# Turning the order of value copy and score product on the sampled slots of a cross-attention stage

## The chip, the cores and the metric

The kernel runs on one core of one Trainium2 chip. The metric is the device time of one execution in microseconds (us), measured on that core; lower is better.

## The reference

The program is one decoder layer over x (4 batches, 1024 tokens, 256 features) in float32: a causal self-attention with rotary positions, a cross-attention that samples its keys and values, and a quantised feed-forward network, each followed by a residual and a layer norm. The change lies in the cross-attention. For each of 16 heads of 16 features, each token computes five places in a context of 77 tokens (offsets projected from the token, plus a reference point), and reads keys and values there by linear interpolation between two neighbours:

```
i0 = floor(ix);  i1 = i0 + 1;  dx = ix - i0
sk = 0.5 * ((1 - dx) * K[i0] + dx * K[i1])       # five places for each token and head
sv = 0.5 * ((1 - dx) * V[i0] + dx * V[i1])
scores = einsum('bhqd,bhqkd->bhqk', q / sqrt(16), sk)
attn = softmax(scores)                           # over the five places
ctx = einsum('bhqk,bhqkd->bhqd', attn, sv)
out = ctx @ Wo.T + bo
```

## The kernel before, in words

The kernel is three blocks in a row: `attention`, `cross_attention` and `feed_forward`. In each, every engine has its own program, written out by hand, and the engines meet at semaphores. An engine carries out its program in order, so a wait holds up all that stands behind it.

`cross_attention` goes over 4 batches of 16 heads. Numbered through, the heads are n = 0 to 63, b is the batch and h the head in it. A head has four units u, each of two tiles of 128 tokens. The gather is a matmul with a one-hot matrix: TensorE spreads the row of positions over the partitions (`broadcast`, L1858, into one of two broadcast buffers of two PSUM banks), ScalarE turns it into a one-hot matrix (`make_onehot`, L2030, one for each of the five places), and TensorE multiplies it with the table of keys and values in three bfloat16 pieces (`sample`, L1877, 30 matmuls for each unit). The table holds, for each context token, key and value and their differences to the neighbour.

The result of a unit lies in a slot of two PSUM banks. There are two slots, `sam`, and they take turns. The left part of a slot, `0:W`, has the sampled keys, the part `W:2 * W` the sampled values. Two readers empty it. ScalarE copies the values to the tile `vs` (`copy_values`, L2037). VectorE multiplies the keys with the queries into the tile `prod` (`multiply`, L2183), and sums the products one unit later (`reduce_`, L2190).

The order of things on each engine, for unit u of head n:

- TensorE: the broadcasts of the next head that `AHEAD[u]` names (two for u = 0, one each for u = 1, 2, 3), then perhaps a rider, then the sample. A broadcast waits until the one-hot two broadcasts back is made. The first sample of a head waits for all five one-hots of that head.
- ScalarE: the one-hots of the next head that `AHEAD[u]` names, then the rider's copy if it has one, then the value copy; in unit 2 of every fourth head also the exponentials (L2044).
- VectorE: the reading of a rider if it has one, the multiplication, parts of the softmax of the four heads before (scores L2207 and L2208 in unit 0 of the first head of a round, their maximum in unit 1, weights in unit 0 of the second head), and in units 1 and 3 of the third and fourth heads of a round a `gather` (L2252) that sums weighted values of the round before into `ctx2`.
- GpSimd: weighting the values (L2454 and L2457) once the weights are there, computing the positions of the next batch, adding biases, normalising.

A round is four heads. The first value copy of a round waits until the gathers of the round but one before are done (semaphore `s_c2`), since it writes into their buffer.

A rider is a small job of another kind, carried out in the free end of the slot of a unit (`seat`): transposing the tokens of the next batch ("x1T", heads 0 and 1), projecting offsets ("off", 2 and 3), keys and values ("kv", 5 and 6), queries ("q", 9 to 11), transposing positions ("i0", 14 and 15), transposing the context of the batch before ("cT", 2 to 4) and projecting its output ("out", 5 to 8). "x1T", "q", "i0" and "cT" are copied out by ScalarE, "kv", "off" and "out" are read by VectorE. `RIDERS_AT` gives head and unit of each. In the last batch only "cT" and "out" riders remain. The "cT" riders in head 4 transpose the second half of the features, and so wait for the gather at the end of head 3.

The two readers of a slot are in a fixed sequence. Before the change:

```
act.wait_ge(s_sam, ...)    # ScalarE: sample done -> rider copy, value copy, then_inc(s_vc)
dve.wait_ge(s_vc, ...)     # VectorE: value copy done -> read rider, multiply, then_inc(s_prod)
pe.wait_ge(s_prod, ...)    # TensorE: multiplied -> the slot is free (wait_slot)
```

Of the kernel before, what the change touches and what calls it, by code (L numbers as in the profile page):

```python
# [1426 lines left out]
UNITS = TT // 2  # L1427
# [266 lines left out]
def cross_attention(nc, dram, y, psum, hidden, opening, rest, signals):  # L1694

    ctx = ExitStack()
    with ctx:
# [125 lines left out]
        def _(pe):  # L1823
            def wait_slot(kind, b, i):

                k = place[kind, b, i] - 2
                if k < 0:
                    return
                for kind, b, i in order[k]:
                    if kind == "s":  # L1830
                        pe.wait_ge(s_prod, UNITS * b + i + 1)
                    elif kind == "x1T":
                        pe.wait_ge(s_x1Tc, count(kind, b, i))
                    elif kind == "kv":
                        pe.wait_ge(s_kvr, count(kind, b, i))
                    elif kind == "off":
                        pe.wait_ge(s_offr, count(kind, b, i))
                    elif kind == "q":
                        pe.wait_ge(s_qc, RIDERS["q"] * (b - 1) + i + 1)
                    elif kind == "i0":  # L1840
                        pe.wait_ge(s_i0T, count(kind, b, i))
                    elif kind == "cT":
                        pe.wait_ge(s_c2T, count(kind, b, i))
                    else:
                        pe.wait_ge(s_done, count(kind, b, i))
# [161 lines left out]
                        unit(*rider)  # L2007
                    sample(n, u)
            pe.wait_ge(s_oh, NK * HEADS_ALL)
            pe.wait_ge(s_prod, UNITS * HEADS_ALL)  # L2010
            pe.wait_ge(s_c2T, count("cT", LATE, TILE_PAIRS - 1))
            for t in range(len(early)):
                late_out(t, 0)
# [7 lines left out]
        def _(act):  # L2021
            A = nc.scalar

            def make_onehot(n, k):

                m = NK * n + k
                if k == 0 and n >= 2:
                    act.wait_ge(s_sam, UNITS * (n - 1))
                act.wait_ge(s_bc, m + 1)
                A.activation(onehot[:, n % 2, k, :], bc[m % 2], ACT.Relu).then_inc(s_oh, 1)  # L2030

            def copy_values(n, u):
                r, j = divmod(n, HG)
                if j == 0 and u == 0 and r >= 2:
                    act.wait_ge(s_c2, r - 1)
                act.wait_ge(s_sam, UNITS * n + u + 1)
                A.activation(vs[:, r % 2, j, 2 * u:2 * u + 2, :], slot("s", n, u)[:, :, W:2 * W], ACT.Copy)\  # L2037
                 .then_inc(s_vc, 1)

# [37 lines left out]
            for n in range(HEADS_ALL):  # L2077
                b, h = divmod(n, H)
                r, j = divmod(n, HG)
                for u in range(UNITS):  # L2080
                    if n + 1 < HEADS_ALL:
                        for k in AHEAD[u]:
                            make_onehot(n + 1, k)
                    rider = rider_at(b, h, u)
                    if rider:
                        act.wait_ge(s_sam, UNITS * n + u + 1)
                        copy_unit(*rider)
                    copy_values(n, u)
                    if u == EXPS_AT and j == SOFT_AT and r:
                        exps(r - 1)  # L2090
                    if u == EXPS_AT and n == HEADS_ALL - LAST:
                        exps(ROUNDS - 1)
# [5 lines left out]
        def _(dve):  # L2098
# [75 lines left out]
            def multiply(n, u):  # L2174
                b, h = divmod(n, H)
                m = UNITS * n + u
                if h == 0 and u == 0:
                    dve.wait_ge(s_qb, BIAS_PARTS * (b + 1))
                dve.wait_ge(s_vc, m + 1)
                if m >= 2:  # L2180
                    dve.wait_ge(s_red, m - 1)
                qh = q[b % 2][:, 2 * u:2 * u + 2, h * HD:(h + 1) * HD].unsqueeze(2)
# [104 lines left out]
            for n in range(HEADS_ALL):  # L2287
                b, h = divmod(n, H)
                r, j = divmod(n, HG)
                for u in range(UNITS):  # L2290
                    rider = rider_at(b, h, u)
                    if rider:
                        dve.wait_ge(s_vc, UNITS * n + u + 1)
                        read_unit(*rider)
                    multiply(n, u)
                    x = ROUNDS - 1 if n >= HEADS_ALL - LAST else r - 1
# [760 lines left out]
```

## Time and profile before

| | |
|---|---|
| median of 3 runs | 2028.45 us (2028.06 to 2029.52) |
| the profiled execution | 2028.06 us, span in the trace 2026.2 us |
| TensorE matmul | 1826.8 us busy, 90% of the span |
| VectorE | 1507.5 us, 74% |
| GpSimd | 1486.9 us, 73% |
| ScalarE | 1321.9 us, 65% |
| cross-attention stage | about 1366 to 1870 us of the span |

An engine is busy while it works on an instruction; waits and the issue of DMAs don't count. The ends of matmuls are modelled. The span is measured from the first to the last instruction, and the execution's own time lies 1.9 us above it.

### The profile page before, as it was taken

What the parts mean: (1) busy time and instruction counts of PE and PEld (TensorE: products, weight loads), DVE (VectorE), ACT (ScalarE), POOL (GpSimd) and SP (SyncE); (2) the same over time, 40 slices, a digit from 0 to 9 for tenths busy, and PEclk for the clock granted to TensorE, in tenths of its full rate; (3) what the DMA queues carried; (4) which work ended last, traced back from release to release, by engine and by line L of the source; (5) the groups of instructions that cost most, each with busy time, mean ns of one, the idle gap of its engine ahead of it and who ended that gap; (6) DMA issues with size and microseconds to landing.
All of it is one profiled execution on the core that took longest, in us unless ns stands there. A gap on an engine that the chain in (4) does not pass through costs nothing. (4 is left out here: it accounts for less than half of the span.)

```text
span 2026.2 us, 43254 instructions
## 1 busy us (share of the span) xinstructions
PE 1826.8 (90%) x17206; PEld 1112.2 (55%) x17210; DVE 1507.5 (74%) x2145; ACT 1321.9 (65%) x1803; POOL 1486.9 (73%) x1117
## 2 busy tenths in 40 slices
PE   6979999999999999999999999889999999897476
PEld 3545555455545554554555555447777778676233
DVE  6756868779678778787886886636777777779787
ACT  4546656656566566666665656658797887986387
POOL 0757869778778697696787887565988889849357
PEclk8989999999999999999999999899999999998697
DMA  7022042031131320321312215010000000000002
GB/s 236 29 53 69 17 105 69 17 83 47 40 79 28 84 69 17 85 66 40 74 43 53 69 27 152 12 34 3 14 3 8 3 2 3 2 3 2 2 1 83
DMA packets 57735, 92.38 MB, mean 46 GB/s; under 512 B 25536, under 2 KB 35776, under 8 KB 53568
## 3 DMA queue, kind: packets, MB, share of 16 engines
q1 hardware_dynamic: 48320, 89.36, 16.9%
q8 instruction: 137, 2.24, 0.5%
q10 hardware_dynamic: 9216, 0.27, 0.2%
q14 instruction: 62, 0.51, 0.1%
HBM read 51.33 MB, written 4.46 MB: 28 GB/s over the span
## 5 line engine op out<-in xcount | busy, mean ns | idle before, releaser
L1350 POOL TENSOR_TENSOR acc<-acc,probs 128x1024 f32<-128x1024 f32 (+3 forms) x320 | 585.3, 1829 | 113.4 <-ACT probs L863 83.3
L863 ACT ACTIVATE probs<-psum 128x1024 f32<-128x1024 f32 (+3 forms) x384 | 290.6, 811 | 166.7 <-PE psum L604 166.7
L807 ACT ACTIVATE chunks<-psum 128x1024 bf16<-128x1024 f32 x288 | 281.9, 1026 | 130.1 <-PE psum L563 84.6
L2030 ACT ACTIVATE onehot<-psum 128x1024 bf16<-128x1024 f32 x320 | 327.7, 1054 | 2.7 <-PE psum L1858 2.6
L1078 DVE TENSOR_REDUCE lows<-chunks 128x2 f32<-128x1024 bf16 (+1 forms) x224 | 266.9, 1218 | 76.4 <-ACT chunks L807 66.5
L1877 PE MATMUL psum<-pieces,onehot 128*128 128x64 bf16 x7680 | 277.1, 196 | 14.4 <-DVE prod L2183 14.0
L1877 PEld LDWEIGHTS psum<-pieces,onehot 128*128 128x128 bf16 x7680 | 259.8, 100 | 45.4 <-issue 21.2
L1329 POOL TENSOR_SCALAR_AFFINE_SELECT probs<-probs 128x256 f32<-128x256 f32 x256 | 149.8, 603 | 138.8 <-ACT probs L863 138.7
L596 PE MATMUL psum<-operands 64*128 64x512 f32 (+3 forms) x1056 | 213.9, 517 | 14.5 <-ACT chunks L807 12.0
L1012 DVE SCALAR_TENSOR_TENSOR turned<-staged,bqk,rot 128x512 f32<-128x512 f32 x128 | 160.1, 1290 | 64.0 <-ACT staged L845 64.0
L2454 POOL TENSOR_TENSOR vs<-vs,wgt 128x1280 f32<-128x1280 f32 x63 | 149.5, 2373 | 67.8 <-DVE wgt L2231 67.5
L2183 DVE TENSOR_TENSOR prod<-psum,xq 128x320 f32<-128x320 f32 x256 | 125.0, 488 | 96.9 <-ACT vs L2037 91.8
L1072 DVE TENSOR_TENSOR chunks<-chunks,later 128x512 bf16<-128x512 bf16 (+1 forms) x160 | 130.0, 813 | 84.9 <-ACT chunks L807 84.9
L620 PE MATMUL psum<-probs,first_vals 128*64 128x512 f32 (+3 forms) x768 | 148.9, 505 | 8.7 <-ACT probs L863 3.6
L620 PE MATMUL psum<-probs,vals 128*64 128x512 f32 (+3 forms) x768 | 147.8, 502 | 7.6 <-POOL probs L1329 7.6
L2037 ACT ACTIVATE vs<-psum 128x320 f32<-128x320 f32 x256 | 118.8, 464 | 51.0 <-PE psum L1877 42.6
L845 ACT ACTIVATE staged<-psum 128x1024 f32<-128x1024 f32 x64 | 65.6, 1024 | 125.1 <-PE psum L510 107.3
L1016 DVE SCALAR_TENSOR_TENSOR staged<-staged,bqk,rot 128x512 f32<-128x512 f32 x128 | 143.2, 1158 | 2.3
L596 PEld LDWEIGHTS psum<-operands 64*128 64x128 f32 x1056 | 89.8, 188 | 98.5 <-issue 49.7
L1858 PE MATMUL psum<-i0T,near 32*128 32x512 bf16 x640 | 122.3, 394 | 12.7 <-ACT onehot L2030 7.6
L1347 POOL COPY acc<-probs 128x1024 f32<-128x1024 f32 x64 | 69.9, 1092 | 77.7 <-ACT probs L863 77.7
L1366 POOL TENSOR_TENSOR turned<-turned,staged 128x512 f32<-128x512 f32 x60 | 96.8, 1613 | 30.1 <-DVE staged L1016 30.1
(277 smaller groups left out, 3675.1 us busy)
## 6 DMA issues: line engine op xcount, KB each, us to landing
operands<-turned SPq DMA_DIRECT2D x84, 256.0 KB, 5.0
rden<-inverse_rows SPq DMA_DIRECT2D x64, 256.0 KB, 3.8
last_operands<-turned SPq DMA_DIRECT2D x40, 256.0 KB, 5.0
raw<-in_wqk SPq DMA_DIRECT2D x30, 256.0 KB, 4.4
y<-in_x SPq DMA_DIRECT2D x1, 4096.0 KB, 17.5
wo<-in_wo SPq DMA_DIRECT2D x16, 256.0 KB, 2.6
out<-res SPq DMA_DIRECT2D x16, 256.0 KB, 2.1
raw<-in_wv SPq DMA_DIRECT2D x15, 256.0 KB, 4.3
```

Of the source, the lines that this page charges most:

```text
L596: nc.tensor.matmul(dst[:, hh, 0:width], ops[n % OBUF][rows, 1, kt * P:(kt + 1) * P].bitcast(F32), ops[n % OBUF][rows, 0, a:a + width].bitc ...
L620: last = nc.tensor.matmul(obank[rows, hf, a - hf * BANK:BANK], vals[i % 2][:, kt, 2 * p + hh, :], probs[u % PBUF][:, hh, 0:width], start=k ...
L807: nc.scalar.activation(chunks[k % MBUF][:, :, :], slot("max", n, c)[:, :, :], ACT.Copy, scale=-1.0)\
L863: nc.scalar.activation(probs[u % PBUF][:, :, 0:width], slot("s", n, u)[:, :, 0:width], ACT.Exp, scale=1.0 / D ** 0.5).then_inc(s_exp, 1)
L1012: V.scalar_tensor_tensor(out=dst, in0=x, scalar=b, in1=table[:, tok], op0=ALU.add, op1=ALU.mult)\
L1016: V.scalar_tensor_tensor(out=x, in0=x, scalar=b, in1=table[:, tok], op0=ALU.add, op1=ALU.mult)\
L1078: V.tensor_reduce(lows[:, :, place_of[0]:place_of[-1] + 1:step], src[:, :, 0:len(parts) * width].rearrange("p h (k q) -> p h k q", q=width ...
L1329: G.affine_select(block, block, [[0, 2], [1, P]], ALU.is_ge, 0.0, base=0, channel_multiplier=-1)\
L1350: G.tensor_tensor(dst, dst, src, ALU.add).then_inc(s_acc, 1)
L1877: last = nc.tensor.matmul(out, onehot[:, n % 2, k, tok:tok + P], pieces[b % 2][p][:, h, :, :].rearrange("p (s c) d -> p s (c d)", s=2), st ...
L2030: A.activation(onehot[:, n % 2, k, :], bc[m % 2], ACT.Relu).then_inc(s_oh, 1)
L2454: G.tensor_tensor(v, v, w.broadcast_to([P, TT * NK * 2, HD]), ALU.mult).then_inc(s_wm, 1)
```

## The change

It turns the sequence of the two readers of a slot. VectorE now waits for the sample (`s_sam`), for its riders as well as for the multiplication. ScalarE's value copy waits for the multiplication (`s_prod`), and TensorE takes a slot again once the value copy is done (`s_vc`). On ScalarE the value copy now stands ahead of the rider's copy; that copy's own wait for the sample goes, since the value copy ahead of it is later than the sample. No instruction that computes is added or removed.

```diff
@@ wait_slot (TensorE)
                     if kind == "s":
-                        pe.wait_ge(s_prod, UNITS * b + i + 1)
+                        pe.wait_ge(s_vc, UNITS * b + i + 1)
@@ behind the last sample (TensorE)
             pe.wait_ge(s_oh, NK * HEADS_ALL)
-            pe.wait_ge(s_prod, UNITS * HEADS_ALL)
+            pe.wait_ge(s_vc, UNITS * HEADS_ALL)
@@ copy_values (ScalarE)
-                act.wait_ge(s_sam, UNITS * n + u + 1)
+                act.wait_ge(s_prod, UNITS * n + u + 1)
@@ loop over the units (ScalarE)
+                    copy_values(n, u)
                     rider = rider_at(b, h, u)
                     if rider:
-                        act.wait_ge(s_sam, UNITS * n + u + 1)
                         copy_unit(*rider)
-                    copy_values(n, u)
@@ multiply (VectorE)
-                dve.wait_ge(s_vc, m + 1)
+                dve.wait_ge(s_sam, m + 1)
@@ loop over the units (VectorE)
                     if rider:
-                        dve.wait_ge(s_vc, UNITS * n + u + 1)
+                        dve.wait_ge(s_sam, UNITS * n + u + 1)
                         read_unit(*rider)
```

## Rows read from the trace of the kernel before

**Rows 1.** The page, busy us of each engine, share of the span, instructions.
```profile
PE 1826.8 (90%) x17206; PEld 1112.2 (55%) x17210; DVE 1507.5 (74%) x2145; ACT 1321.9 (65%) x1803; POOL 1486.9 (73%) x1117
```

**Rows 2.** Stretches: the whole stage and its second batch; length, busy us, clock.
```profile
1366.00:1870.00 504.00, 462.86 (x9124) 369.75 (x9122) 380.81 (x833) 415.80 (x673) 405.65 (x243) 0.97 0.02 4
...
1491.90:1622.90 131.00, 122.41 (x2341) 98.22 (x2338) 96.70 (x214) 107.73 (x176) 114.56 (x70) 0.96 0.02 5
```

**Rows 3.** Groups by line, 1366 to 1870 us: busy us, mean ns, idle before.
```profile
L2030 ACT ACTIVATE onehot<-psum 128x1024 bf16<-128x1024 f32 x313 | 321.2, 1055 | 0.3 <-PE psum L1858 0.2
L2037 ACT ACTIVATE vs<-psum 128x320 f32<-128x320 f32 x256 | 118.8, 464 | 51.0 <-PE psum L1877 42.6 <-DVE ctx L2252 8.1
...
L2183 DVE TENSOR_TENSOR prod<-psum,xq 128x320 f32<-128x320 f32 x256 | 125.0, 488 | 96.9 <-ACT vs L2037 91.8 <-issue 0.2
...
L2208 DVE TENSOR_TENSOR soft<-soft,sc 128x160 f32<-128x160 f32 (+1 forms) x16 | 11.8, 736 | 0.5
```

**Rows 4.** Waits, 1366 to 1870 us: us in total, times, longest.
```profile
DVE prod L2183 <- ACT vs L2037: 91.8, 113, 7.9
POOL vs L2454 <- DVE wgt L2231: 65.4, 12, 14.9
ACT vs L2037 <- PE psum L1877: 42.6, 52, 2.1
...
PEld psum L1858 <- ACT onehot L2030: 18.7, 42, 1.1
PEld psum L1877 <- DVE prod L2183: 18.6, 29, 1.5
```

**Rows 5.** Instructions in order, batch 1, heads 10 and 11: start, us, what.
```profile
1580.69 1.04 PE L1877 MATMUL psum<-pieces,onehot 128*128 128x64 bf16 x30
...
1581.77 0.38 ACT L2056 ACTIVATE xq<-psum 128x256 f32<-128x256 f32 x1 [0.66 <-PE psum L1877]
...
1581.98 1.05 PE L1877 MATMUL psum<-pieces,onehot 128*128 128x64 bf16 x30
1582.05 0.43 ACT L2037 ACTIVATE vs<-psum 128x320 f32<-128x320 f32 x1
1582.36 1.03 ACT L2030 ACTIVATE onehot<-psum 128x1024 bf16<-128x1024 f32 x1
1582.57 0.49 DVE L2183 TENSOR_TENSOR prod<-psum,xq 128x320 f32<-128x320 f32 x1 [0.21 <-ACT vs L2037]
...
1583.44 0.09 PEld L1858 LDWEIGHTS psum<-i0T,near 32*128 32x128 bf16 x2 [0.39 <-ACT onehot L2030]
...
1583.77 1.16 PE L1921 MATMUL psum<-xwq,x1T 128*128 128x128 f32 x8
```

**Rows 6.** Instructions in order, batch 1, head 6, unit 1.
```profile
1546.41 0.44 ACT L2037 ACTIVATE vs<-psum 128x320 f32<-128x320 f32 x1 [0.93 <-PE psum L1877]
...
1547.23 0.48 DVE L2183 TENSOR_TENSOR prod<-psum,xq 128x320 f32<-128x320 f32 x1
```

**Rows 7.** Instructions in order, batch 1, end of head 3.
```profile
1514.29 1.04 PE L1877 MATMUL psum<-pieces,onehot 128*128 128x64 bf16 x30
...
1516.16 0.49 DVE L2183 TENSOR_TENSOR prod<-psum,xq 128x320 f32<-128x320 f32 x1 [0.93 <-ACT vs L2037]
...
1523.08 0.69 PE L1942 MATMUL psum<-xident,ctx 128*128 128x128 f32 x2 [3.41 <-DVE ctx L2252]
...
1523.57 1.81 PE L1877 MATMUL psum<-pieces,onehot 128*128 128x64 bf16 x30
```

**Rows 8.** Instructions in order, batch 1, head 12.
```profile
1595.74 0.45 ACT L2037 ACTIVATE vs<-psum 128x320 f32<-128x320 f32 x1
...
1596.19 1.28 DVE L2208 TENSOR_TENSOR soft<-soft,sc 128x160 f32<-128x160 f32 x1
...
1597.40 0.48 DVE L2183 TENSOR_TENSOR prod<-psum,xq 128x320 f32<-128x320 f32 x1
...
1598.82 0.34 ACT L2044 ACTIVATE soft<-soft 128x160 f32<-128x160 f32 x1 [1.39 <-DVE soft L2216]
```

## The prediction

> **What bounds the kernel now.** I read the page's busy shares first [rows 1]: TensorE 90%, VectorE 74%, ScalarE 65%, GpSimd 73%. No engine is full, so an average decides nothing. The edit touches only the cross-attention stage, so I cut that stage out with the table of stretches [rows 2]: 504 us, of which TensorE is busy 463, ScalarE 416, GpSimd 406, VectorE 381. It holds 64 heads of four units, so 504 / 64 = 7.9 us a head, against 463 / 64 = 7.2 of TensorE work. The stage is a chain of small handovers close to TensorE's pace. What lies before and after it is not edited, and the printed chain that ended last lies wholly behind the stage, so it says nothing here.
>
> The grouped lines give the costs of the parts [rows 3]: a one-hot (O) 1055 ns, a value copy (V) 464, a multiply (M) 488. The waits then show who is late for whom [rows 4]. VectorE waits 91.8 us for value copies, which is the largest wait and the one that the edit removes. TensorE waits much less: 18.7 us at the broadcast for a one-hot (two broadcast buffers), 18.6 us at a sample for a multiply (two slots); a matmul row has its own part beside its weight row's. A VectorE wait is worth something only where TensorE or ScalarE later waits for VectorE.
>
> **What the edit does.** It removes no instruction and adds none. 256 times, the order after a sample (S) turns from S, V, M, slot free into S, M, V, slot free. The loop of a slot has the same three members, so by itself it costs nothing: 1.04 + 0.46 + 0.49 = 2.0 us, against 2 units of at least 1.24 us each. That is the case for no change. What does change is the phase: M moves ahead by about V, V back by about M. So VectorE's other work (scores, gathers) may start 0.44 us earlier or more, and everything queued on ScalarE behind V starts later: the next one-hot, the exponentials, the copies of riders. Their waiters are the next broadcasts on TensorE, the next head's first sample (it needs all five one-hots), and VectorE's weights. GpSimd, which also waits for the copies, mostly waits longer for the weights (65.4 us [rows 4]), so a copy late by 0.5 us is hidden there; without that cover it would cost 0.5 us a round, 8 us over 16 rounds. No DMA is issued behind a moved step.
>
> **Heads 9 to 11, with query riders.** Follow [rows 5]. The third sample runs 1580.69 to 1581.73. ScalarE then does the rider copy at 1581.77, V at 1582.05 and the fifth one-hot at 1582.36, done at 1583.39. TensorE meanwhile does the fourth sample from 1581.98 and the first broadcast of the next head; its second broadcast waits 0.39 us for exactly this one-hot and starts at 1583.44. The path is already tight. Afterwards it reads: S ends 1581.73, M 1581.78 to 1582.27, V from 1582.30, rider copy 0.31 later, one-hot about 0.28 after that, done near 1583.9. The broadcast starts near 1583.95, 0.5 us late, and the query rider behind it at 1583.77 is as late. Nothing covers it. Three heads in three batches: 9 x 0.5 = **+4.5 us**.
>
> **Head 8, with an output rider in the third unit.** VectorE now reads the rider (0.42 us) and multiplies before V. The path to the one-hot grows by up to 0.42 + 0.54; VectorE comes there somewhat earlier and the fourth unit has no rider to cover it. I take 0.5 of the 0.96: 4 x 0.5 = **+2 us** (bounds 0 and 3.8).
>
> **Heads 5 to 7, key, value and output riders.** A full rider stands in most units. In [rows 6] ScalarE sits idle 0.93 us before V until the sample ends. V moves from 1546.41 to about 1547.3, behind the reading and M; the idle time takes it, and the one-hot behind it is needed a whole unit of 2.28 us later. **0 us** for 12 heads. Without this cover each head would pay 0.9 us, 11 us in all.
>
> **Heads paced by ScalarE** (short riders or none): heads 0, 1, 2, 4 and 12 to 15 of the first three batches, and 0 to 4 and 9 to 15 of the last, 36 in all. In many units M is ready long before ScalarE is done with its one-hot, and V pays nothing. V pays where VectorE is late. Head 12 in [rows 8] shows it: V at 1595.74, but M only at 1597.40, because the scores take VectorE's time. Before, ScalarE went on with the next one-hot and V. Now V must stand behind the M that ends at 1597.88, minus some 0.8 us that VectorE gained by starting earlier. That would be a loss of about 1.4, but ScalarE stood idle there anyway for 1.39 us before the exponentials at 1598.82. Replaying the stretch, I get the last one-hot 0.5 us late, of which a part is caught up. Likewise I get 0.4 for head 1, where the weights hold up M, 0.35 for head 13 and 0.15 for heads 14, 15 and 0 together, as the early gather pays there. Between nothing and the full 0.54 (M and two handovers of some 0.03) I take 0.25: 36 x 0.25 = **+9 us** (bounds 0 and 19.4).
>
> **Where the earlier M pays.** At the end of head 3, TensorE waits for VectorE's last gather, 3.41 us before the transpose at 1523.08 [rows 7]. VectorE runs without a gap into that gather from the M at 1516.16, before which it waited 0.93 us for V. The sample had ended at 1514.29 + 1.04 = 1515.33, so M can start 0.75 us earlier, and so can the transpose. Three batches have that transposition: 3 x 0.75 = **-2.2 us**. At the other ends of rounds the first V waits for a gather already, then for a reduction and M behind it too; gain and loss are about equal, so 0.
>
> The riders' copies behind V are within the terms above. The tail, from the last sample on, is VectorE's and GpSimd's; V is not on its path: 0.
>
> **The sum.** 4.5 + 2 + 0 + 9 - 2.2 = +13.3 us. The profiled execution took 2028.06 us, with 2026.2 as its span; the median is 2028.45, 0.4 above. 2028.06 + 13.3 = 2041.4 us.
>
> A lock is a further term. The scores' second step takes 736 ns on average [rows 3] and 1.28 us beside GpSimd's work in head 12 [rows 8]. If all 16 took 1.28, that would be 8.7 us more on VectorE; all of them vanishing would free 11.8. I take no change, as the neighbours on GpSimd hardly move. The Trainium skill (SBUF — State Buffer, SBUF: two separate sides) says of the port pair that the two engines share that a VectorE operation with two SBUF inputs is fully blocked while a GpSimd operation that reads SBUF holds it. By that rule the phase of VectorE against GpSimd matters and the sum would move within 13.3 - 11.8 and 13.3 + 8.7, by the row as taken it stays 13.3; the stretched 1.28 us is in line with the rule.
>
> **Rivals.** (B) Faster: the early multiply wins. Place: round ends and score heads. VectorE has 91.8 us of waits for V; if they become a lead of 0.75 us at each of the 16 round ends, 12 us go, and the tight one-hot path takes back 6.5 (heads 8 to 11): 2022.5 us. It decides if ScalarE's wait for M in the paced heads averages near 0. For it: the 3.41 us wait. Against: in such heads ScalarE, not VectorE, sets the pace. The Trainium skill (Perfetto Trace Analysis, Optimization Strategy) says to find what blocks an engine's gaps and make it start sooner; applied to VectorE's gaps this is rival B, but the trace has TensorE as the fullest engine, and its slot is freed no sooner than before.
>
> (C) No change: the loop is only turned, two slots and ScalarE's slack take the shift: heads 8 to 11 lose less than read, 2028. For it: equal loop lengths. Against: the 0.39 us wait in [rows 5], which leaves no slack.
>
> (D) The clock. After the 3.41 us wait the next sample took 1.81 us instead of 1.04 [rows 7], at the lower of the clock's two levels; the stage's granted clock is 0.97 [rows 2]. If the new waits of 0.9 us instead of 0.39 bring one such slow sample for each of about 16 heads, 16 x 0.77 = 12 us: 2053.7. Against: the 0.39 us waits are followed by normal matmuls. The Trainium skill (TensorE: Matmul & The Clock Gate, A second HAM failure mode) describes short idles between groups of matmuls that make the clock fall again and again; by it rival D would come true, and the slow sample in the rows behind a long wait speaks for the fall though not for short waits.
>
> (E) Full price everywhere: 64 x 0.54 = 35 us, 2063, if no head's slack covers V's wait. [Rows 6] speak against it.
>
> **How the numbers follow.** Forecast 0.60, B 0.10, C 0.12, D 0.10, E 0.08. The forecast's own range, from the bounds of the 36 heads and head 8, is +2.3 to +24.5: 2030.4 to 2052.6. For 8 in 10 I add C and D: 2026 to 2056; B and E stay out. A measurement of this kernel tells about 0.2% (4 us) from no change. Faster: B, 0.10. Within: most of C, 0.11. Slower: 0.79.
>
> **What would show it.** VectorE's wait for value copies goes from 91.8 us to almost nothing, and ScalarE waits for the multiply instead, some 40 to 90 us. TensorE's wait at the broadcast for one-hots rises from 18.7 by 5 to 15 us (heads 8 to 11: 0.9 us each instead of 0.39). Samples wait for the value copy instead of the multiply. Query units stay 2.28 us; key and output heads keep their length. The wait before the first transpose of head 4 falls from 3.41 to about 2.7. The second batch, 131 us [rows 2], becomes about 134. The stages before and after keep their length. I am wrong if the broadcast wait doesn't rise, if ScalarE's waits for the multiply fall where it had been idle anyway, or if VectorE's lead reaches the round ends.

## The result and the profile after

The kernel after the change takes 2061.27 us (median of 4 executions, 2056.59 to 2063.22), the kernel before beside it 2028.26 us (4 executions, 2026.48 to 2029.52). The ratio is 1.0155, 95% interval 1.0140 to 1.0172. That is 33 us slower, where 13.3 us were forecast; 2061.3 lies above the range of 2026 to 2056.

The profiled execution took 2058.7 us with a span of 2056.6, 30.4 above the span before; the readings of this trace are of that one execution. The page's first part, as in [rows 1], shows the same work in a longer span:

```profile
PE 1832.1 (89%) x17210; PEld 1117.3 (54%) x17210; DVE 1509.4 (73%) x2145; ACT 1324.4 (64%) x1803; POOL 1490.9 (72%) x1117
```

The stretches answer to [rows 2]: length, busy us of PE, PEld, VectorE, ScalarE and GpSimd, clock, DMA share and GB/s. The first line is the part ahead of the stage, the second the second batch of the stage, the third the whole stage, from the first value copy (V) to the end of the last. The fourth is that stage in the kernel before.

```profile
0.00:1362.00 1362.00, 1266.12 (x7580) 691.78 (x7581) 1004.24 (x1090) 811.54 (x992) 999.39 (x787) 0.98 0.25 63
...
1499.20:1638.50 139.30, 124.00 (x2343) 99.52 (x2340) 98.78 (x213) 108.53 (x176) 112.98 (x69) 0.95 0.02 5
...
1363.93:1901.98 538.05, 472.02 (x9112) 376.63 (x9111) 385.21 (x833) 418.52 (x673) 405.60 (x243) 0.95 0.02 4
```
```profile
1366.79:1868.81 502.02, 461.94 (x9114) 369.18 (x9112) 379.72 (x831) 415.52 (x673) 404.54 (x242) 0.97 0.02 4
```

The second batch grew from 131.0 to 139.3 us with 1.6 us more of TensorE's busy time in it. The four batches, each from its first V to that of the next, grew by 10.2, 8.3, 8.8 and, over the 15 heads up to the last, 8.7 us: 36 in all. (The stage began 2.9 us earlier than before, and what follows the first V of the last head was 2.7 us shorter: 36.0 - 2.9 - 2.7 = 30.4. The part ahead is not edited, and over all the kernels below the stage begins anywhere from 1361.6 to 1371.9.)

The stage's 36 us have two parts. TensorE stood idle 66.0 us where it was 40.1, so 26 more, and it was busy 10 us more, although the edit adds it no work. Those 10 are the clock: over the stage it is granted 0.95 where it was 0.97, and the trace has TensorE at the lower of its two levels, half the full speed, for 52.5 us of the stage, in 12 stretches, where it was 33.2 us, in 7. Half of the 19.3 us between them is 9.7 us of work held back. The waits of the stage answer to [rows 4]: us in total, times, longest.

```profile
ACT vs L2037 <- DVE prod L2182: 119.3, 133, 2.8
DVE prod L2182 <- PE psum L1877: 102.2, 110, 7.1
...
PEld psum L1858 <- ACT onehot L2030: 70.0, 61, 2.1
...
PEld psum L1877 <- ACT vs L2037: 7.1, 13, 1.3
```

ScalarE now waits 119.3 us for the multiply (M). VectorE's 91.8 us of waits for value copies are gone by name only: M waits 102.2 us for the sample instead. Samples wait less than before, 7.1 against 18.6. What grew is TensorE's wait for the one-hot (O) at the broadcast: 18.7 to 70.0 on the weight row. In the stage before, none of these waits was 1.2 us or longer; now 23 are, and they hold 38.1 us.

Following the first V of each head through both traces gives how much longer each head became:

```
head                 batch 0   batch 1   batch 2   batch 3    sum    forecast
0                     -0.3       0.1       0.1       0.0     -0.1
1                      1.0       1.1       1.1       0.1      3.1
2                      0.7       0.5       0.5       0.8      2.5
3                     -0.1      -1.1      -1.1      -0.7     -3.0    -2.2 (batches 1 to 3)
4                      1.8       2.2       2.3       3.0      9.3
5, 6                   0.2       1.3       1.1       2.1      4.7     0
7                      1.3       0.6       1.8       2.4      6.1     0
8                      1.0       0.4       0.5       0.0      1.9    +2
9 to 11                1.0       1.0       1.0      -0.1      3.0    +4.5 (3 batches)
12                     0.7       0.9       1.1       0.3      3.0
13                     2.2       0.8      -0.4       0.1      2.7
14, 15                 0.7       0.8       0.6       0.7      2.8
```

The heads forecast as paced by ScalarE (the same 36) come to 22.5 us, not 9. Heads 4 and 7 alone hold 15.4. Here is head 4 of batch 1, instructions in order:

```profile
1536.29 1.04 PE L1877 MATMUL psum<-pieces,onehot 128*128 128x64 bf16 x30
1536.34 1.54 POOL L2371 TENSOR_TENSOR dx<-off 128x640 f32<-128x640 f32 x1
1536.44 1.63 DVE L2215 TENSOR_TENSOR soft<-soft,smax 128x160 f32<-128x160 f32 x1
...
1538.59 0.49 DVE L2182 TENSOR_TENSOR prod<-psum,xq 128x320 f32<-128x320 f32 x1
1539.12 0.44 ACT L2037 ACTIVATE vs<-psum 128x320 f32<-128x320 f32 x1 [1.28 <-DVE prod L2182]
...
1539.72 0.34 ACT L2044 ACTIVATE soft<-soft 128x160 f32<-128x160 f32 x1
1539.94 1.03 ACT L2030 ACTIVATE onehot<-psum 128x1024 bf16<-128x1024 f32 x1
...
1541.02 0.09 PEld L1858 LDWEIGHTS psum<-i0T,near 32*128 32x128 bf16 x2 [2.10 <-ACT onehot L2030]
```

The third sample ends at 1537.33, but M comes only at 1538.59: VectorE is inside its softmax part. V, the rider's copy and the exponentials line up behind M, the fifth one-hot stands behind all three, and the next head's second broadcast waits 2.10 us. In batch 0 the subtraction L2215 was not stretched (0.33 us); there the scores in unit 0 (1.69 and 0.86 us) made M late. In batch 3 M was late nowhere, 0.1 us behind its sample in each of head 4's units, and yet the head lost 3.0 us. There it is the clock. The first two rows below are the one-hot wait and the second sample, the third is the third sample, and the last line is the stretch around them, with 0.50 granted:

```profile
1803.13 0.10 PEld L1858 LDWEIGHTS psum<-i0T,near 32*128 32x128 bf16 x2 [1.13 <-ACT onehot L2030]
...
1806.57 1.81 PE L1877 MATMUL psum<-pieces,onehot 128*128 128x64 bf16 x30
...
1809.33 1.81 PE L1877 MATMUL psum<-pieces,onehot 128*128 128x64 bf16 x30
```
```profile
1805.60:1812.40 6.80, 6.80 (x79) 5.13 (x79) 3.37 (x9) 3.90 (x9) 0.00 (x0) 0.50 0.01 2
```

Before, the four samples of this head took 1.04 us each. Head 7 of batch 1, where statistics and a gather make the burst:

```profile
1565.36 1.39 DVE L2107 BATCH_NORM_STATS2 stats<-y 128x6 f32<-128x256 f32 x4
1566.28 1.04 PE L1877 MATMUL psum<-pieces,onehot 128*128 128x64 bf16 x30
...
1567.05 1.27 DVE L2251 TENSOR_REDUCE ctx<-vs 128x128 f32<-128x640 f32 x1
1568.24 0.41 DVE L2130 TENSOR_TENSOR y<-psum,y 128x256 f32<-128x256 f32 x1
1568.58 0.48 DVE L2182 TENSOR_TENSOR prod<-psum,xq 128x320 f32<-128x320 f32 x1
1569.09 0.44 ACT L2037 ACTIVATE vs<-psum 128x320 f32<-128x320 f32 x1 [1.76 <-DVE prod L2182]
1569.42 1.02 ACT L2030 ACTIVATE onehot<-psum 128x1024 bf16<-128x1024 f32 x1
1570.49 0.10 PEld L1858 LDWEIGHTS psum<-i0T,near 32*128 32x128 bf16 x2 [1.85 <-ACT onehot L2030]
```

### The profile page after: what moved, and what is told of

Read it like the earlier page. It is cut to its first block and busy times, and to the rows that moved or that the text cites. A ratio compares the mean times of both kernels' runs of the same rounds, so it can differ in the third digit from the quotient of the medians.

```text
span 2056.6 us, 43182 instructions
## 1 busy us (share of the span) xinstructions
PE 1832.1 (89%) x17210; PEld 1117.3 (54%) x17210; DVE 1509.4 (73%) x2145; ACT 1324.4 (64%) x1803; POOL 1490.9 (72%) x1117
## 3 DMA queue, kind: packets, MB, share of 16 engines
q8 instruction: 137, 2.24, 0.4%
## 5 line engine op out<-in xcount | busy, mean ns | idle before, releaser
L2030 ACT ACTIVATE onehot<-psum 128x1024 bf16<-128x1024 f32 x320 | 322.7, 1038 | 2.7 <-PE psum L1858 2.7
L1877 PE MATMUL psum<-pieces,onehot 128*128 128x64 bf16 x7680 | 281.7, 197 | 7.3 <-ACT vs L2037 3.9
L1877 PEld LDWEIGHTS psum<-pieces,onehot 128*128 128x128 bf16 x7680 | 264.2, 101 | 37.3 <-issue 22.1
L1012 DVE SCALAR_TENSOR_TENSOR turned<-staged,bqk,rot 128x512 f32<-128x512 f32 x128 | 157.9, 1273 | 63.3 <-ACT staged L845 63.3
L2182 DVE TENSOR_TENSOR prod<-psum,xq 128x320 f32<-128x320 f32 x256 | 124.9, 488 | 107.9 <-PE psum L1877 102.2
L2037 ACT ACTIVATE vs<-psum 128x320 f32<-128x320 f32 x256 | 113.6, 444 | 121.2 <-DVE prod L2182 119.3
L1858 PE MATMUL psum<-i0T,near 32*128 32x512 bf16 x640 | 128.1, 401 | 58.1 <-ACT onehot L2030 54.9
```

Of the source, the lines that this page charges most:

```text
L1012: V.scalar_tensor_tensor(out=dst, in0=x, scalar=b, in1=table[:, tok], op0=ALU.add, op1=ALU.mult)\
L1877: last = nc.tensor.matmul(out, onehot[:, n % 2, k, tok:tok + P], pieces[b % 2][p][:, h, :, :].rearrange("p (s c) d -> p s (c d)", s=2), st ...
```

## The experiments

Three theories are named in the expectations. **T1**: the loss runs over the fifth one-hot, which stands behind unit 2's V. **T2**: each turned unit costs about the same. **T3**, formed after the eighth run: VectorE's bursts hold up the multiply, and since the change ScalarE's queue, with the one-hots in it, hangs on that. Each run was timed beside the kernel before on the same chip (medians 2027.2 to 2028.8); ratios are to it, with 95% intervals. Where waits are shown they are those of the profiled execution: us in total, times, longest. The line numbers of a kernel shift with its edit; one-hot, V and M are named in each row.

### The order turned in some units only

```diff
+def turned(n, u):
+    return u == 2          # the second kernel: u != 2
...
-                        pe.wait_ge(s_vc, UNITS * b + i + 1)
+                        pe.wait_ge(s_vc if turned(b, i) else s_prod, UNITS * b + i + 1)
...
-                act.wait_ge(s_prod, UNITS * n + u + 1)
+                act.wait_ge(s_prod if turned(n, u) else s_sam, UNITS * n + u + 1)
...
-                dve.wait_ge(s_sam, m + 1)
+                dve.wait_ge(s_sam if turned(n, u) else s_vc, m + 1)
```

Riders follow the order of their unit. Expected of the kernel with only unit 2 turned:

> The order is turned in the third unit (u = 2) of every head only; units 0, 1 and 3 keep the order of before. Theory T1 (the loss runs over the fifth one-hot: its only forerunner on ScalarE is unit 2's value copy, and the second broadcast of the next head waits for it): one quarter of the turned units carries most of the loss, +18 to +30 us against before, and the broadcast's wait for one-hots stays near the 70 us of the changed kernel, above 50. Rival T2 (each turned unit costs the same, some 33 / 4): +8 us, wait near 30 us.

Measured: 2108.94 us (2106.60 to 2110.76), ratio 1.0392 (1.0377 to 1.0408), 80 us slower. Expected of all units but unit 2:

> The order is turned in units 0, 1 and 3, unit 2 keeps the order of before: its value copy waits for the sample alone. T1: +0 to +10 us against before, and the broadcast's wait for one-hots near the 18.7 us of before, below 35. T2: +25 us, wait above 50 us.

Measured: 2044.09 us (2040.51 to 2045.87), ratio 1.0071 (1.0056 to 1.0087), 15 us slower. Waits of the kernel with only unit 2 turned:

```profile
DVE prod L2193 <- ACT vs L2043: 165.3, 123, 8.1
ACT vs L2043 <- DVE prod L2193: 115.0, 64, 4.5
...
PEld psum L1863 <- ACT onehot L2036: 92.5, 65, 2.7
```

For unit 2 alone T2 said 8 us and T1 18 to 30: both fall by size, T2 the further. VectorE waits for V in three units and ScalarE for M in the fourth: a chain through both queues, in which unit 2's M stands behind unit 1's M, which still hangs on unit 1's V. Unit 2's V starts 1.54 us behind the end of its sample on average, where it is 1.19 with all units turned and 0.25 before. Of 79 us that the stage grew, TensorE's busy time has 27, at a granted clock of 0.92, and its idle time 52; why these are so large stays open. All units but unit 2 cost 15 us, between T1's 0 to 10 and T2's 25, and the one-hot wait is 59.0 us, where T1 had said below 35. So part of the loss does not need unit 2's turn. The two runs don't add up (80 + 15 against 33), so the edit can't be priced unit by unit.

### Unit 2's value copy behind the fifth one-hot

The kernel after, with one thing moved: unit 2's V and rider copy stand behind unit 3's one-hot on ScalarE (the exponentials stay ahead of it). Then the same move in the order of before.

```diff
-                    copy_values(n, u)
...
+                    empty += [(n, u)]
+                    while empty and (u not in (2,) or empty[0] != (n, u)):
+                        m, v = empty.pop(0)
+                        copy_values(m, v)
...
```

The rider's copy, not shown, follows its V. In the order of before the loop is `for v in [[0], [1], [], [2, 3]][u]`, with the rider's copy ahead of V.

> All units turned as in the changed kernel, but on ScalarE unit 2's value copy (and rider copy) stands behind the fifth one-hot instead of ahead of it. T1: the one-hot no longer waits for the multiply, so most of the loss is gone: 2028 to 2042 us, broadcast's wait for one-hots below 20 us, while samples may wait more for value copies. T2 (or a loss from the multiply's or the slot's wait as such): stays within 5 us of the changed kernel, 2056 to 2063 us.

Measured: 2023.75 us (2015.51 to 2027.19, 7 executions), ratio 0.9966 (0.9947 to 0.9984). That is faster than both kernels, and below what either theory had said; the one-hot wait, 26.3 us in the stage, is above T1's 20. The same move on the kernel before:

> The kernel before, its order of readers kept, with only the move of e3: on ScalarE unit 2's value and rider copies stand behind the fifth one-hot. T1 says that the wait at the broadcast (18.7 us) goes nearly away, and that unit 2's multiply, which here hangs on the copy, comes about 1 us later; the slot is needed only 2 units on. If the move alone is the gain of e3, this is as fast as e3 or faster: 2018 to 2025 us. If the early multiply is part of it (T1 with VectorE's lead at the round ends worth something), it is slower than e3: 2026 to 2034 us.

Measured: 2055.71 us (2050.11 to 2058.88), ratio 1.0129 (1.0110 to 1.0149). Waits of the first:

```profile
ACT vs L2037 <- DVE prod L2188: 65.0, 96, 2.0
...
PEld psum L1858 <- ACT onehot L2030: 26.3, 51, 1.3
```

and of the second:

```profile
PE psum L1877 <- DVE prod L2184: 25.5, 39, 1.8
...
PEld psum L1858 <- ACT onehot L2030: 7.3, 9, 1.3
```

With the one-hot ahead of the late copy, the loss is gone and 5 us are gained on top: the loss can be undone at this one place in ScalarE's queue, which shows that it reaches TensorE by way of the one-hot. TensorE's idle time in the stage is 39.7 us, that of before (40.1); the gain on top lies in its busy time, 454.2 against 461.9. In the order of before the same move costs 28 us, where the expectation had 6 at most, although it takes the one-hot wait down to 7.3. There M hangs on V, so unit 2's M starts 2.24 us behind its sample instead of 1.35, and the samples wait 25.5 us on the matmul row for M instead of 14.0. The early multiply is what lets V be late.

### Other ways around the fifth one-hot

The fifth broadcast and one-hot one unit earlier (`AHEAD = [[0, 1], [2], [3, 4], []]`), on the kernel after:

> The changed kernel with the fifth one-hot and its broadcast moved a unit ahead (units make 2, 1, 2, 0 one-hots instead of 2, 1, 1, 1), so that it hangs on unit 1's value copy and not on unit 2's. T1: the wait at the next head's broadcasts falls to below 30 us, but the fifth broadcast now waits for the third one-hot behind unit 0's copy, so not all comes back: 2032 to 2050 us. T2: 2056 to 2063 us, as no value copy's wait has gone.

Measured: 2035.53 us (2033.54 to 2040.14), ratio 1.0033 (1.0020 to 1.0045): 26 of the 33 us come back. The wait did not fall below 30 us as expected (67.8 us in the stage), but it is in more and shorter pieces: 12 of 1.2 us or longer with 15.6 us, not 23 with 38.1. TensorE's idle time in the stage is hardly less either, 64.1 us against 66.0. In the profiled execution, what came back is busy time, 445.7 us against 472.0, at a granted clock of 0.99 instead of 0.95: 13.8 us at the lower level instead of 52.5, which by the same reckoning is 19 us of work. The copies of every unit behind the next unit's one-hots:

> All units turned as in the changed kernel, and on ScalarE every unit's value and rider copy stands behind the next unit's one-hots. T1: no one-hot hangs on its own unit's multiply any more, the broadcast's wait for one-hots falls below the 31 us of e3, ScalarE's wait for multiplies from 65 us to below 30; but the last unit's copy stands behind two one-hots and frees its slot late, so samples wait for value copies, 20 us or more: 2015 to 2035 us. T2: no better than e3, as the copy and slot waits remain: 2030 us or more.

Measured: 2029.94 us (2026.30 to 2033.25, 11 executions), ratio 1.0007 (0.9998 to 1.0016). The copy ahead of a one-hot is now a unit older, TensorE waits 1.0 us for one-hots in the stage, and the time is that of before. The slots are now what is short: samples wait 28.2 us for V, against 7.1.

### A fixed delay on ScalarE

The kernel before, with one more ScalarE instruction in every head, which copies a constant into a tile that nobody reads, behind V in unit 2, and then in unit 0:

```diff
+                if u == 2:
+                    A.activation(spare[:, :, :], ident[:, :].unsqueeze(1).broadcast_to([P, 3, P]), ACT.Copy)
```

> The kernel before with one extra ScalarE instruction of about 0.5 us (a copy of the identity to a tile that nobody reads) behind unit 2's value copy, so ahead of the fifth one-hot; the order of the readers stays. It measures the price of that one-hot's lateness by itself. T1: +20 to +33 us (64 heads by 0.3 to 0.5). T2, by which the order of the readers costs and not the lateness of the one-hot: +0 to +12 us, about the same as e8.

Measured: 2036.43 us (2034.99 to 2041.28), ratio 1.0046 (1.0031 to 1.0061).

> As e7, but the extra instruction stands behind unit 0's value copy, so ahead of the third one-hot. Its broadcast slot is needed two broadcasts later. T1: only the heads that ScalarE paces pay, +5 to +16 us, clearly less than e7. T2: the same as e7.

Measured: 2037.07 us (2031.92 to 2039.22), ratio 1.0041 (1.0027 to 1.0054). The group of the extra instruction in the first (duration ns min/median/max), and its wait:

```profile
L2041 ACT ACTIVATE spare<-xident x64: 514/526/876, 1367.9 to 1875.5; 128x384 f32<-128x384 f32 x64
```
```profile
PEld psum L1859 <- ACT onehot L2031: 39.4, 56, 1.3
```

This was the run that broke T1 in its simple form: it had said 20 to 33 us. 64 delays of 0.526 us, 34 us of work, cost 8 to 9 us, the same in either unit, as T2 had said. No one-hot wait is longer than 1.3 us, though their sum rose from 18.7 to 39.4. Head by head, the delay in unit 2 costs 0.41 us in each of heads 8 to 10 of the first three batches and nothing in heads 5 and 6; the one in unit 0 nothing in any of these but 0.15 once. So a fixed shift in one unit can't make 33 us. What differs in the change is that the shift is not fixed, and T3 came from this. But the change shifts V in all four units, and four such delays, if they added, would come to some 35 us; a delay in every unit was not run, so this rival stands.

### VectorE's bursts

The gather sums one of the five places instead of five, so four fifths of the context sum are left out of the output; 1274 ns become 277. On the kernel before and after:

```diff
-  vs[:, r % 2, j, :, :].rearrange("p t (k c d) -> p t d k c", k=NK, c=2)[:, :, :, :, 0],
+  vs[:, r % 2, j, :, :].rearrange("p t (k c d) -> p t d k c", k=NK, c=2)[:, :, :, 0:1, 0],
```

> The kernel before with each gather on VectorE summing one of its five places instead of all (its output leaves out four fifths of the context sum): some 0.25 us instead of 1.28 us each, 63 us less work on VectorE. It is the base for e10. T3 (new, formed after e1 to e8: what costs is not a fixed half microsecond but that VectorE's bursts, gathers, softmax and statistics, hold up the multiply that ScalarE's queue and so the one-hots now hang on): the kernel before gains a little, 2005 to 2025 us, as its slots are freed sooner.

Measured: 2011.44 us (2010.80 to 2015.79), ratio 0.9931 (0.9915 to 0.9948).

> The changed kernel with the same shortened gathers (four fifths of the context sum left out). T3: the gap between the two orders shrinks from 33 us to 10 to 22 us, as one class of bursts is gone and softmax and statistics remain; waits of 1.2 us and more at the broadcast, 24 times in the changed kernel, become 15 or fewer. T1 or T2 (a fixed price for each head or unit): the gap stays 28 us or more.

Measured: 2036.95 us (2032.26 to 2038.81), ratio 1.0047 (1.0031 to 1.0062). The gap between the orders is 25.5 us, between what the two theories gave (10 to 22 and 28 or more): not decided by this. The 13 long one-hot waits in the stage are as T3 said, 15 or fewer. Head 7 lost 0.84 us in every batch instead of 0.6 to 2.4; head 4, whose burst is the softmax, still lost 1.8 to 3.1 in the first three batches.

Then the bursts of the kernel after moved, with nothing left out: gathers, lengths and statistics from unit 1 to unit 2, the softmax maximum and subtraction from unit 1 to 2 and the exponentials from unit 2 to 3.

```diff
-EXPS_AT = 2
-GATHER_AT = [(2, 1), (2, 3), (3, 1), (3, 3)]
+EXPS_AT = 3
+GATHER_AT = [(2, 2), (2, 3), (3, 2), (3, 3)]
-LENGTHS_AT = (3, 1)
+LENGTHS_AT = (3, 2)
-X2_STATISTICS_AT = [(7, 1), (9, 2)]
+X2_STATISTICS_AT = [(7, 2), (9, 2)]
-                    if x >= 0 and (j, u) == (first, 1):
+                    if x >= 0 and (j, u) == (first, 2):
```

> The changed kernel with VectorE's bursts of unit 1 moved behind unit 2's multiply: gathers in units 2 and 3 instead of 1 and 3, the scores' maximum in unit 2 (exponentials in unit 3), lengths and first statistics in unit 2. No work is left out. T3: unit 2's multiply is in time, the long waits for the fifth one-hot go, part of them comes back at unit 3's copy: 2030 to 2050 us, waits of 1.2 us and more at the broadcast 12 or fewer. T1 or T2: 2055 to 2065 us, as every copy still hangs on its multiply.

Measured: 2040.58 us (2037.90 to 2044.42), ratio 1.0069 (1.0053 to 1.0086). Waits:

```profile
ACT vs L2037 <- DVE prod L2182: 99.7, 140, 2.0
PEld psum L1858 <- ACT onehot L2030: 63.3, 79, 1.3
```

20.7 us come back, as T3 had said, and the longest one-hot wait falls from 2.1 to 1.3 us, though their sum falls only from 70.0 to 63.3. Unit 2's V starts 0.87 us behind its sample instead of 1.19. As with the fifth broadcast, most of what came back in the stage is TensorE's busy time (457.5 us against 472.0, granted clock 0.99 against 0.95), and only 4 us are idle time (61.9 against 66.0). The softmax part alone:

> The changed kernel with only the scores' maximum moved behind unit 2's multiply and the exponentials to unit 3. T3 by the table of heads (head 4 lost 9 us over four batches, head 12 3 us, all first heads of a round): 8 to 14 us come back, 2046 to 2053 us. If the gathers are the cause: within 3 us of the changed kernel.

Measured: 2046.14 us (2045.41 to 2047.66), ratio 1.0088 (1.0072 to 1.0104), 15 come back. Head 4 of batch 1 went from 11.24 to 9.21 us, where before the change it took 9.09. Gathers, lengths and statistics alone:

> The changed kernel with only gathers, lengths and the first statistics moved behind unit 2's multiply. T3 by the table of heads (head 7 lost 6 us, and e10 with short gathers brought it to 3.4): 4 to 10 us come back, 2050 to 2056 us. If the softmax part is all: within 3 us of the changed kernel.

Measured: 2056.06 us (2053.75 to 2057.51), ratio 1.0135 (1.0118 to 1.0152), 5 come back; the two parts come to 20, near the 20.7. The same moves on the kernel before, as a control:

> The control of e11: the kernel before with all bursts moved as in e11. T3: there unit 2's value copy does not hang on the multiply, so the move is worth little, 2020 to 2032 us, and the gap between the orders is 10 to 18 us instead of 33. If the move helps both alike (2005 to 2012 us), T3 is wrong.

Measured: 2044.61 us (2042.46 to 2045.55), ratio 1.0076 (1.0057 to 1.0095). The expectation missed: the move costs the old order 16.5 us, since the gathers now reach the ends of the rounds (heads 3, 7, 8 and 11 account for all of it in the stage). Waits:

```profile
ACT vs L2037 <- DVE ctx L2252: 17.0, 11, 2.7
PEld psum L1858 <- ACT onehot L2030: 14.2, 38, 0.9
```

The waits at the ends of rounds rose from 8.1 to 17.0. The control is thus no clean one, since the move has a cost of its own there. Still it speaks for T3: with the bursts away from the third sample, the new order is level with the old one (ratios 1.0069 and 1.0076, whose intervals overlap), not 33 us behind. TensorE's idle time in the stage is still 9 us more in the new order (61.9 against 52.6); its busy time is 8 us less. Both repairs together, unit 2's copy behind the one-hot and the bursts moved:

> e3 and e11 together: turned order, unit 2's copies behind the fifth one-hot, VectorE's bursts behind unit 2's multiply. T3: both act on the same path, so together little more than e3: 2015 to 2028 us, the candidate for a version that beats both kernels. T1: as e3, 2019 to 2028 us. If moving the bursts makes unit 3's copy late instead, slower than e3: above 2028 us.

Measured: 2034.62 us (2030.55 to 2037.89), ratio 1.0039 (1.0025 to 1.0053), 11 us slower than the copy's move alone. T3 missed here, and the expectation's third case came: unit 3's M starts 0.69 us behind its sample instead of 0.36, and its V 1.21 instead of 0.93. Once nothing urgent hangs on unit 2's late M, the move of the bursts only costs.

### Where TensorE's time went in each kernel

From the profiled executions, the stage from the first V to the end of the last, in us. The last column counts one-hot waits of 1.2 us or longer in it.

```
kernel                                 stage    busy   idle  at lower clock  long waits
before                                 502.0   461.9   40.1       33.2        0
after                                  538.1   472.0   66.0       52.5       23 (38.1)
only unit 2 turned                     581.1   489.3   91.9       96.5       39 (71.8)
all but unit 2 turned                  520.1   465.0   55.1       35.2        7 (10.2)
after, unit 2's copy behind one-hot    494.0   454.2   39.7       13.8        1 (1.3)
before, the same                       529.9   459.7   70.2       35.1        1 (1.4)
after, fifth broadcast early           509.8   445.7   64.1       13.8       12 (15.6)
after, all copies one unit late        508.2   457.1   51.0       23.9        0
before, delay in unit 2                513.1   461.8   51.3       24.9        3 (4.0)
before, delay in unit 0                512.8   465.1   47.7       38.5        0
before, short gather                   491.9   457.4   34.5       24.2        0
after, short gather                    516.6   461.4   55.2       28.5       13 (21.0)
after, bursts moved                    519.3   457.5   61.9       14.3        3 (4.1)
after, softmax part moved              524.7   464.6   60.1       32.0       13 (21.5)
after, gathers moved                   530.3   464.7   65.6       34.3        9 (14.2)
before, bursts moved                   517.7   465.1   52.6       45.0        0
after, copy and bursts moved           514.7   458.9   55.9       24.6        6 (10.0)
```

The samples are the same 30 matmuls each time, so their busy time is the cleanest measure of the clock: 275.3 us in the stage before, 279.9 after, 264.0 with the fifth broadcast early, 269.3 with the bursts moved. The granted clock held over the executions too: 0.957 to 0.963 of the whole kernel after, 0.966 to 0.970 with the bursts moved. In the trace after, ten of the stage's 12 stretches at the lower level begin within 2.5 us of the end of a one-hot wait of 1.1 to 2.1 us; other such waits, as the one of 1.85 us at 1570.49, had none behind them.

## Why the prediction was wrong

**Direction and path were right.** The forecast said slower, over the fifth one-hot and the next head's second broadcast. Samples wait for the value copy and less than before, VectorE's wait for copies is gone (it waits for the sample instead), and the part ahead of the stage kept its busy time. ScalarE's wait for M (119 us, forecast 40 to 90) and TensorE's for the one-hot (51 us more, forecast 5 to 15) went far beyond what was foretold. The forecast's own upper bound has a slip besides: 4.5 + 3.8 + 19.4 - 2.2 is 25.5, not 24.5. Term by term:

**Heads 9 to 11, +4.5: 3.1 us in the first three batches.** 0.58 in each of heads 9 and 10, where 0.5 was read off. The path of [rows 5] in the trace after, head 10 of batch 1:

```profile
1593.14 1.04 PE L1877 MATMUL psum<-pieces,onehot 128*128 128x64 bf16 x30
1594.28 0.49 DVE L2182 TENSOR_TENSOR prod<-psum,xq 128x320 f32<-128x320 f32 x1 [0.19 <-PE psum L1877]
1594.80 0.44 ACT L2037 ACTIVATE vs<-psum 128x320 f32<-128x320 f32 x1 [0.66 <-DVE prod L2182]
1595.14 0.38 ACT L2056 ACTIVATE xq<-psum 128x256 f32<-128x256 f32 x1
1595.40 1.03 ACT L2030 ACTIVATE onehot<-psum 128x1024 bf16<-128x1024 f32 x1
```

From the sample's end to the one-hot's start it is 1.22 us where it was 0.63. Head 11 got it back at the end of the round (-0.14).

**Head 8, +2: 1.9.** The number fits, in part by luck: in batches 0, 2 and 3 samples of that head ran at the lower clock, 2.5 us in all, which no term of the forecast had. **The gain at the end of head 3, -2.2: -2.9 in the three batches with that transpose, 1 to 3.** In batch 1 the transpose's wait for the gather fell from 3.41 to 0.59 us, more than the 0.7 foretold, but the broadcast ahead of it now waits 1.96 for a one-hot, so that the head gained 1.1:

```profile
1529.35 0.10 PEld L1858 LDWEIGHTS psum<-i0T,near 32*128 32x128 bf16 x2 [1.96 <-ACT onehot L2030]
...
1530.54 0.69 PE L1942 MATMUL psum<-xident,ctx 128*128 128x128 f32 x2 [0.59 <-DVE ctx L2251]
```

**"Heads 5 to 7 ... 0 us": 10.8 us, the first step that failed.** The cover of [rows 6] was read in head 6, unit 1, and held in head 6 (0.16 or 0.17 us in three batches). It was carried over to head 7, where VectorE runs from the statistics into a gather and M is 1.3 us late after the sample.

**"Between nothing and the full 0.54 ... I take 0.25: 36 x 0.25 = +9": 22.5 us, the second.** Its upper bound was no bound. The price of V behind M was taken as M's own duration and two handovers. But V inherits all that VectorE still has to do when the sample ends: the waits for M reach 2.8 us. By the modelled ends of the samples, V of unit 2 started 0.25 us behind its sample before and 1.19 after, on average over the 64 heads, and V of unit 3 0.29 and 1.15. So V moved by 0.9 us just where the fifth one-hot and the next head's first ones stand behind it. The prediction saw it in head 12 [rows 8], where it read a loss of 1.4 us, and then averaged it down to the range of M's duration; head 12 lost 0.7 to 1.1 in the first three batches. Heads 2, 9 and 10 fit 0.54 well (0.5 to 0.7 in the first three batches), although 2 and 10 have gathers, and head 4 lost 2.3 on average.

**The clock, left out of the sum: 10 us, the third.** The forecast had it as rival D and argued that waits like the 0.39 us of [rows 5] are followed by normal matmuls. The waits did not stay at 0.9 us; 23 were 1.2 or longer, and TensorE was busy 10 us more over the same work.

What the runs show of the parts: the one-hot behind V carries the loss (moving V behind it brings TensorE's idle time back to 39.7 us). Moving the bursts brings back 20.7 us, but in the stage of the profiled execution 15 us less are busy time and 4 idle time. How the 26 us of idle time divide between a fixed shift of each V and the bursts is not shown: a fixed delay in one unit of four made 11 or 8 us of idle time by itself.

**The lock** was priced at no change. The scores' second step, on which it went, took 10.2 us before and 9.8 after. But with its two neighbours, the first step and the subtraction, it is 23.8 us before and 28.2 after on 160 elements (15 times each). In head 4 of batches 1 and 2 the subtraction took 1.63 us instead of 0.33, starting 0.10 us after GpSimd's operation at 1536.34 and ending 0.19 after it. The Trainium skill (SBUF — State Buffer, SBUF: two separate sides) says that a VectorE operation with two SBUF inputs is blocked for the whole of a GpSimd operation that reads SBUF and holds the shared ports; the rows of head 4 agree with it. So the phase did matter, by 4.4 us on VectorE; how much of that reached TensorE is not shown.

**The rivals.** B (faster) fell in this kernel, but its early multiply is worth something: with V off the urgent path it gives 2023.75, and of the 8 us that the stage is shorter 4.8 lie in head 3, at whose end the wait of [rows 7] lay. C fell. D, the clock, came true beside the forecast's own mechanism: sample rows of more than 1.5 us went from 10 to 19, the samples of the stage from 275.3 to 279.9 us, and all of TensorE's busy time in it from 461.9 to 472.0, where D had 12. The Trainium skill (TensorE: Matmul & The Clock Gate, A second HAM failure mode) tells of short idles between groups of matmuls that make the clock fall again and again; the trace agrees, with stretches at the lower level behind one-hot waits of 1.1 to 2.1 us. E gave 2063, near the result, but by a wrong mechanism: it had 0.54 in every head, and the heads lost anything from nothing (0 and 15) over 0.5 to 0.7 (9, 10 and mostly 2) to 2.3 (4).

**What stays open**: why turning unit 2 alone costs as much as 80 us; how the idle time divides between the fixed shift and the bursts; and why the number of long one-hot waits doesn't order all kernels (with the gathers moved, 9 such waits are left and only 5 us came back; with the fifth broadcast early, 12 and 26 us).

## What to carry to other kernels

When a wait is moved to another engine's in-order queue, price it by how late the engine waited for can be, burst by burst, and not by the mean duration of the operation; then name what stands behind the waiting instruction. Here 91.8 us of waits on the less urgent engine became 102.2 us of waits for something else on the same engine, and TensorE's wait for one-hots grew by 51 us. Look at how long single waits get, too, and at the granted clock: one version here kept nearly the same idle time in shorter pieces and won 26 of the 33 us back, most of it through the clock. If the new order has a merit of its own, put the instruction that now waits behind the urgent one in its queue: that made the same change 5 us faster instead of 33 slower.

## What the runs showed of the hardware

VectorE's subtraction of 128x160 took 0.33 us at the median before and after; the longest was 0.66 us before and 1.63 after, the latter beside a GpSimd operation of 1.54 us. The multiply, which has one input in PSUM, took 488 ns on average in both. ScalarE has more slack than its queue suggests: 34 us of added work over the stage cost 8 to 9 us in either of the two places where it was put. And TensorE's granted clock dropped after single waits of one to two microseconds, in a stage of which it is busy 88%: 52.5 us of the stage were at the lower level with 23 one-hot waits of 1.2 us or more, 14.3 us with 3. Their number alone does not order the kernels, since it was 13.8 us with 12 of them in another.
